# Layer 0 attention: relative values a step later, turning in 128-column units, a mask spread over query groups, and folding by half sequences

**Profile.** How to read it: one execution, slowest core, us unless ns; L and a number is a source line. 1 busy time by engine, 2 the same in 40 slices (tenths; PEclk the granted TensorE clock), 3 DMA queues, 4 the chain that set the end, 5 groups by cost and what they waited for, 6 DMA issues and landing times. The chain is left out here.

```text
span 1369.3 us, 42738 instructions
## 1 busy us (share of the span) xinstructions
PE 1089.2 (80%) x17694; PEld 864.0 (63%) x17694; DVE 843.6 (62%) x1685; ACT 695.4 (51%) x1508; POOL 521.2 (38%) x592
## 2 busy tenths in 40 slices
PE   6688888888988875578787587899986569999864
PEld 4466677667766754567676544555555458888863
DVE  4577776777777756800000176799885836666655
ACT  5444444444444435434434374677775446666544
POOL 5332243234323310067777400112110038888750
PEclk9999999999999997779999889899997689999996
DMA  7522222222221012055556620000003046666556
GB/s 204 183 48 42 36 45 43 43 41 44 46 42 35 4 10 72 1 164 161 145 159 172 180 50 1 1 1 2 1 2 86 24 134 185 184 185 180 172 158 190
DMA packets 151312, 118.90 MB, mean 87 GB/s; under 512 B 37552, under 2 KB 128912, under 8 KB 150608
## 3 DMA queue, kind: packets, MB, share of 16 engines
q1 hardware_dynamic: 142032, 97.54, 27.7%
q0 software_dynamic: 9088, 18.63, 4.7%
HBM read 98.18 MB, written 21.00 MB: 87 GB/s over the span
## 5 line engine op out<-in xcount | busy, mean ns | idle before, releaser
L1877 ACT ACTIVATE act_x_m<-ps_h_x_m,fc_bias_x_m 128x256 f32<-128x256 f32 (+1 forms) x480 | 186.2, 450 | 161.5 <-PE ps_h_x_m L1835 156.6
L1835 PE MATMUL ps_h_x_m<-x_T_x_m,fc_x_m 128*128 128x256 f32 (+1 forms) x960 | 206.8, 367 | 4.3 <-issue 1.9
L871 ACT ACTIVATE probT<-ps_t 128x512 f32<-128x512 f32 (+1 forms) x192 | 103.9, 591 | 185.3 <-PE ps_t L721 185.2
L1835 PEld LDWEIGHTS ps_h_x_m<-x_T_x_m,fc_x_m 128*128 128x128 f32 x960 | 168.2, 198 | 24.2 <-issue 3.6
L1985 POOL DMA_INDIRECT x_rows_x_m<-h_dram,token_m x142 | 140.3, 988 | 110.8 <-POOLq L1542 71.1
L1995 POOL DMA_INDIRECT y_dram<-y_x_m,dest_m x142 | 140.9, 992 | 66.0 <-issue 38.3
L1854 PE MATMUL ps_o_x_m<-proj_x_m,act_x_m 128*128 128x128 f32 x1136 | 147.2, 284 | 4.8 <-DVE act_x_m L1899 4.7
L816 DVE TENSOR_REDUCE neg_max<-ps_s 128x8 f32<-128x512 f32 (+1 forms) x64 | 95.4, 1490 | 88.6 <-PE ps_s L707 88.6
L1854 PEld LDWEIGHTS ps_o_x_m<-proj_x_m,act_x_m 128*128 128x128 f32 x1136 | 139.6, 200 | 6.0 <-DVE act_x_m L1899 5.8
L1921 DVE TENSOR_TENSOR y_x_m<-ps_o_x_m,out_rows_m 128x256 f32<-128x256 f32 (+1 forms) x40 | 15.8, 395 | 177.6 <-PE ps_o_x_m L1854 177.6
L721 PE MATMUL ps_t<-ident,prob 128*128 128x128 f32 (+1 forms) x768 | 106.3, 282 | 6.2 <-ACT probT L871 5.5
(11 more groups left out here) (297 smaller groups left out, 2012.5 us busy)
## 6 DMA issues: line engine op xcount, KB each, us to landing
q_spread<-q_dram SPq DMA_DIRECT2D x256, 64.0 KB
fc_x_m<-L_ffn_c_fc SPq DMA_DIRECT2D x40, 256.0 KB
proj_x_m<-L_ffn_c_proj SPq DMA_DIRECT2D x40, 256.0 KB
fc_x_m<-L_ffn_Wi SPq DMA_DIRECT2D x40, 256.0 KB
fc_x_m<-L_ffn_Wg SPq DMA_DIRECT2D x40, 256.0 KB
proj_x_m<-L_ffn_Wo SPq DMA_DIRECT2D x40, 256.0 KB
got_m<-y_dram SPq DMA_DIRECT2D x32, 256.0 KB, 5.2
h_dram<-h_rows_m SPq DMA_DIRECT2D x16, 256.0 KB, 2.3
```

The source lines that it names most:

```text
L871: act.activation(probT[0:ks, store(m, ch), :, (2 * j + s) % 4, :], ps_t[0:ks, t % 2, :].rearrange("p (g c) -> p g c", g=GROUPS), ACT.Copy) ...
L1835: m = pe.matmul(ps_h[:, l, g, f % 2, 0:w], fc[:, slot, l, f * P:(f + 1) * P], x_T[:, slot % 2, 0:w], start=True, stop=True)
L1877: m = act.activation(out[:, slot % 2, f, 0:w], ps_h[:, l, g, f % 2, 0:w], ACT.Tanh if l else ACT.Gelu, scale=0.5 if l else 1.0, bias=fc_bi ...
```

**Starting point.**

| | us |
|---|---|
| Median of 3 runs (lowest, highest) | 1372.63 (1371.88, 1372.93) |
| The profiled execution's own time | 1370.97 |
| Its span in the trace | 1369.3 |
| PE busy in the span | 1089.2 (80%) |
| DVE busy in the span | 843.6 (62%) |
| ACT busy in the span | 695.4 (51%) |
| POOL busy in the span | 521.2 (38%) |

**Task.**

```python
q, k, v = split(x @ Wattn + battn)               # 16 heads of 8 channels
rel = tril(idx[:, None] - idx[None, :])
rk, rv = embk[rel], embv[rel]
att = einsum('bhtd,bhsd->bhts', q, k) * scale + einsum('bhtd,tsd->bhts', q, rk)
att = where(causal, att, -inf)
att = softmax(att)
y1 = einsum('bhts,bhsd->bhtd', att, v)
y2 = einsum('bhts,tsd->bhtd', att, rv)           # relative values
y = (y1 + y2) @ Wproj + bproj
```

**Modification.**

- The relative values of step `m` are computed in step `m + 2`, no longer at the end of `m + 1`. They stand between the first and the second part of the turning of step `m + 1`; their mask on VectorE comes one step later too.
- The two halves of `prob` lie side by side, and turning goes over them in units of 128 columns: 1, 2, 3 and 4 units in the four steps (10 for a sequence, before 12). Where a unit crosses a half, ScalarE copies it in two pieces (13 copies, before 12).
- The mask reads `ps_r` with each element repeated over four query groups and writes 128x1024 elements into `rel_y` (before 128x256).
- `fold` uses one 0/1 matrix for each of four heads, in place of four by four, and runs once for each half of a sequence: 32 matmuls of 128 columns for a sequence, before 64 of 64 columns.
- The first half of the queries of a step gets scores for 32 keys fewer, all in its future.
- GpSimd builds `own_rows` and the smaller `fold` ahead of the stage.

```diff
@@ -385,12 +385,13 @@
             step(pool.tensor_copy(a.query_rows[:, :], view(a.query_ones[:, 0, 0, :], 0, [[1, P]])))
 
-            step(pool.memset(a.fold[:, :, :, :], 0.0))
-            for g in range(4):
-                m = view(a.fold[QUADRANT * g:QUADRANT * (g + 1), g, 0, :], 0, [[5 * HD, 4], [1, HD]])
-                for t in range(4):
-                    step(pool.affine_select(out=m, in_=m, compare_op=ALU.not_equal, fill=1.0, base=-HD * t,
-                                            pattern=[[0, 4], [-1, HD]], channel_multiplier=1))
+            step(pool.memset(a.own_rows[:, :], 1.0))
+            band(a.own_rows[:, :], [[-HD, 4 * 4]], HD)
+            step(pool.memset(a.fold[:, :, :], 0.0))
+            m = view(a.fold[:, 0, :], 0, [[5 * HD, 4], [1, HD]])
+            for r in range(P // HD):
+                step(pool.affine_select(out=m, in_=m, compare_op=ALU.not_equal, fill=1.0, base=-HD * r,
+                                        pattern=[[0, 4], [-1, HD]], channel_multiplier=1))
             pool.wait_ge(q_copied, 1)
@@ -586,7 +587,7 @@
         neg_max = sb("neg_max", [P, 2, GROUPS, 2])
         probT = sb("probT", [P, 3, GROUPS, 4, P])
-        rel_y = sb("rel_y", [P, 2, 2 * NB, H, 4])
+        rel_y = sb("rel_y", [P, 3, NB, H, 4 * 4])
         row_sum, row_inv = sb("row_sum", [P, 2, GROUPS, NB]), sb("row_inv", [P, 2, GROUPS, NB])
...
@@ -619,6 +621,14 @@
             return [(0, min(P, keys(m)))] + ([(1, keys(m) - P)] if keys(m) > P else [])
 
+        def units(m):
+
+            w, h = P, P // 2
+            return ([[(0, 0, h, 0, 0), (h, 0, h, 0, 1)]],
+                    [[(0, 0, w, 0, 0)], [(0, 0, w, 0, 1)]],
+                    [[(0, 0, w, 0, 0)], [(0, 0, h, 1, 0), (h, 0, h, 0, 1)], [(0, h, h, 0, 1), (h, 0, h, 1, 1)]],
+                    [[(0, 0, w, 0, 0)], [(0, 0, w, 1, 0)], [(0, 0, w, 0, 1)], [(0, 0, w, 1, 1)]])[m % NP]
+
         def store(m, ch):
@@ -626,7 +636,16 @@
 
             b, j = place(m)
-            return 12 * b + (0, 2, 4, 8)[j]
+            return 10 * b + (0, 1, 3, 6)[j]
+
+        def copies(m):
+
+            b, j = place(m)
+            return 13 * b + (0, 2, 4, 9)[j]
+
+        def copies_through(t):
+
+            return 13 * (t // 10) + (2, 3, 4, 5, 7, 9, 10, 11, 12, 13)[t % 10]
 
...
@@ -692,8 +711,9 @@
                 for s in range(2):
                     for p in range(GROUPS):
-                        pe.matmul(ps_s[:, p, s * n:(s + 1) * n], a.q_diag[rows(p), b % 2, 2 * j + s, :], a.kT[rows(p), b * T:b * T + n],
-                                  start=s == 0, stop=False, skip_group_check=True)
+                        seen = n - BLOCK * (1 - s)
+                        pe.matmul(ps_s[:, p, s * n:s * n + seen], a.q_diag[rows(p), b % 2, 2 * j + s, :],
+                                  a.kT[rows(p), b * T:b * T + seen], start=s == 0, stop=False, skip_group_check=True)
                 for p in range(GROUPS):
@@ -710,21 +730,21 @@
                 x.then_inc(score, 1)
 
-            def turn(m, s):
-                n = keys(m)
+            def turn(m, part):
+                n = len(units(m))
+                half = (n + 1) // 2
                 pe.wait_ge(expd, m + 1)
-                t = turns(m) + s * len(chunks(m))
-                for ch, ks in chunks(m):
-                    wait(pe, copied, t - 1)
+                for u in range(part * half, min(n, half + part * half)):
+                    t = turns(m) + u
+                    if t >= 2:
+                        pe.wait_ge(copied, copies_through(t - 2))
                     for p in range(GROUPS):
-                        at = s * n + ch * P
-                        x = pe.transpose(ps_t[0:ks, t % 2, p * P:(p + 1) * P], prob[:, m % 2, p, at:at + ks], k.ident[:, :])
+                        x = pe.transpose(ps_t[:, t % 2, p * P:(p + 1) * P], prob[:, m % 2, p, u * P:(u + 1) * P], k.ident[:, :])
                     x.then_inc(turned, 1)
-                    t += 1
 
             def rel_values(m):
                 b, j = place(m)
-                pe.wait_ge(copied, turns(m + 1))
+                pe.wait_ge(copied, copies(m + 1))
                 wait(pe, rel_masked, m)
...
@@ -756,16 +776,14 @@
                 x.then_inc(inv_turned, 1)
 
-            def fold(b, groups):
-                pe.wait_ge(rel_masked, NP * (b + 1))
-                for g in groups:
-                    for h in range(4):
-                        for p in range(GROUPS):
-                            x = pe.matmul(view(ps_y[rows(p), 0, :], 4 * g, [[16, 2 * NB], [1, 4]]), a.fold[:, g, h, :],
-                                          view(rel_y[:, b % 2, 0, 4 * p + h, :], 0, [[4 * H, 2 * NB], [1, 4]]),
-                                          start=False, stop=True, skip_group_check=True)
-                if groups[-1] == 3:
-                    x.then_inc(y_done, 1)
+            def fold(b, half):
+                u = 2 * b + half
+                pe.wait_ge(rel_masked, 2 * (u + 1))
+                for h in range(4):
+                    for p in range(GROUPS):
+                        x = pe.matmul(ps_y[rows(p), 0, P * half:P * (half + 1)], a.fold[:, h, :],
+                                      rel_y[:, u % 3, :, 4 * p + h, :], start=False, stop=True, skip_group_check=True)
+                x.then_inc(folded, 1)
 
@@ -778,9 +796,12 @@
                 if j == 0:
                     if b >= 2:
-                        fold(b - 2, (3,))
+                        fold(b - 2, 1)
                     if exists(m - 1):
                         turn(m - 1, 0)
+                    if exists(m - 2):
+                        rel_values(m - 2)
+                    if exists(m - 1):
                         turn(m - 1, 1)
@@ -789,10 +810,14 @@
                     if exists(m - 1):
                         turn(m - 1, 0)
-                        turn(m - 1, 1)
+                    if exists(m - 2):
+                        rel_values(m - 2)
                 elif j == 2:
                     if exists(m - 1):
                         turn(m - 1, 0)
+                    if exists(m - 2):
+                        rel_values(m - 2)
+                    if exists(m - 1):
                         turn(m - 1, 1)
@@ -801,12 +826,12 @@
                     if tail:
                         denominators(b - 1)
+                    if exists(m - 2):
+                        rel_values(m - 2)
                     if exists(m - 1):
                         turn(m - 1, 1)
                     if tail:
-                        fold(b - 1, (0, 1, 2))
-                if exists(m - 1):
-                    rel_values(m - 1)
+                        fold(b - 1, 0)
 
@@ -820,10 +845,12 @@
 
             def mask(m):
-                b, j = place(m)
+                u = m // 2
                 dve.wait_ge(rel_done, m + 1)
-                dve.tensor_tensor(rel_y[:, b % 2, 4 * j:4 * j + 4, :, :], ps_r[:, 0:T].rearrange("p (w h t) -> p w h t", w=4, h=H),
-                                  view(a.head_mask[:, :], 0, [[0, 4], [0, H], [1, 4]]), ALU.mult).then_inc(rel_masked, 1)
+                wait(dve, folded, u - 2)
+                dve.tensor_tensor(view(rel_y[:, u % 3, 4 * (m % 2), 0, :], 0, [[16, 4 * H], [4, 4], [1, 4]]),
+                                  view(ps_r[:, :], 0, [[4, 4 * H], [0, 4], [1, 4]]),
+                                  view(a.own_rows[:, :], 0, [[0, 4 * H], [4, 4], [1, 4]]), ALU.mult).then_inc(rel_masked, 1)
 
@@ -835,7 +862,7 @@
 
             def normalize(b):
-                dve.wait_ge(y_done, b + 1)
+                dve.wait_ge(folded, 2 * (b + 1))
                 dve.wait_ge(inv_turned, b + 1)
@@ -845,8 +872,8 @@
             for m in range(STEPS):
                 b, j = place(m)
-                if exists(m - 2):
-                    mask(m - 2)
+                if exists(m - 3):
+                    mask(m - 3)
                 if exists(m):
@@ -863,13 +890,14 @@
                 act.activation(p_, p_, ACT.Exp).then_inc(expd, 1)
 
-            def copy(m, s):
-                j = m % NP
-                t = turns(m) + s * len(chunks(m))
-                for ch, ks in chunks(m):
+            def copy(m):
+                j, t = m % NP, turns(m)
+                for unit in units(m):
                     act.wait_ge(turned, t + 1)
-                    act.activation(probT[0:ks, store(m, ch), :, (2 * j + s) % 4, :],
-                                   ps_t[0:ks, t % 2, :].rearrange("p (g c) -> p g c", g=GROUPS), ACT.Copy).then_inc(copied, 1)
+                    for row, to, n, ch, s in unit:
+                        act.activation(probT[to:to + n, store(m, ch), :, (2 * j + s) % 4, :],
+                                       ps_t[row:row + n, t % 2, :].rearrange("p (g c) -> p g c", g=GROUPS),
+                                       ACT.Copy).then_inc(copied, 1)
                     t += 1
@@ -882,8 +910,7 @@
                 b, j = place(m)
                 if exists(m - 1):
-                    copy(m - 1, 0)
```

(11 more changed lines are left out.)

**Forecast.** TensorE and VectorE in lockstep were taken as the bound, with limits of 24.5 and 24.2 us per sequence; settling at 25.4 us saves 1.3 us times 16, 20 us, giving 1353 us, range 1338 to 1369.

**After the run.** The edit saved 2.8% of the run time.

The changed kernel takes 1331.91 us (median of ten runs), the kernel before 1371.7 us on the same chips. The ratio is 0.9716, 95% interval 0.9676 to 0.9756: 39 us less. The forecast was 1353 us, so the direction was right and the gain was twice as large as forecast.

What follows compares the result with a forecast made beforehand.

Steps and rivals of the forecast that it cites:

- Fold and score columns I count as nothing: On TensorE in the attention stage: the changed fold and the fewer score columns were given no gain or cost.
- TensorE alone would allow 26.7 - 2.2 = 24.5 us: TensorE's limit per sequence: 26.7 us less 1.1 us of turning and 1.1 us of waiting for ScalarE.
- The relative values also no longer wait for ScalarE's last copy: On TensorE: a turning unit now covers this wait, 15.9 us in about 14 sequences, 1.1 us each.
- Two turning units fewer, 1.1 us: On TensorE: two of twelve turning units per sequence removed, eight transposes of 0.139 us, 1.1 us.
- VectorE alone would allow 24.2 us: VectorE's limit per sequence: 26.7 us less 5.7 us of waits for scores plus 3.2 us for the longer mask.
- above both limits, at 25.4 us: Sequence time expected from the uneven meeting of TensorE's and VectorE's limits: 1.3 us less per sequence.
- The mask's price: On VectorE: mask grows from 256 to 1024 elements per partition, 0.42 us plus 0.8 us per step.
- In the two long steps VectorE becomes the limit, in the two short ones TensorE gains: Steps with 2048- and 1536-element reduces: 0.99 us of VectorE slack against 0.8 us more; TensorE gains in the other two.
- The way to the other side: Mask ahead of each reduce: its 3.2 us eat TensorE's gain and 0.5 us per sequence more, 1380 us; slower given 0.08.

**Why the direction was right and the size was wrong.**

The main cause of the 39 us is that TensorE stopped standing idle for two things. Its stalls for instructions ("issue" in its list of waits) fell from 2.15 to 0.40 us per sequence of four steps, 28 us over 16 sequences, and its waits for ScalarE's copies from 1.34 us to nothing, 21 us. The work that fell away is worth 1.1 us per sequence, and against that TensorE waits 1.25 us more for VectorE's subtraction. Beside the forecast's terms, in us per sequence (measured: mean of sequences 2 to 14):

| | before | after | change | forecast |
|---|---|---|---|---|
| TensorE busy | 23.47 | 22.39 | -1.08 | -1.1 |
| stalls for instructions | 2.15 | 0.40 | -1.75 | 0 |
| waits for ScalarE | 1.34 | 0 | -1.34 | -1.1 |
| waits for VectorE | 0.27 | 1.52 | +1.25 | +0.9 |
| sequence | 27.22 | 24.33 | -2.89 | -1.3 |

The forecast's +0.9 is the distance from TensorE's limit, 24.5 us, to the 25.4 us at which the sequence was to settle. Three of the four terms came out near their size and together give the forecast gain; the whole excess is the stalls.

- **"Fold and score columns I count as nothing", and "TensorE alone would allow 26.7 - 2.2 = 24.5 us".** This is the step that failed. The fold was compared by its columns, and the limit of 24.5 us carried the 2.15 us of stalls on as if they were work. But the new fold has half as many matmuls, each twice as long, and the stalls depend on how fast instructions are used up. With the fold matmuls of the changed kernel split in two and nothing else touched, 14 us were lost (ratio to before 0.9817 against 0.9716) and the stalls rose from 0.40 to 1.17 us per sequence. With the new mask and fold put alone into the kernel before, it got 15 us faster although VectorE had more to do. The profile before had shown the stalls: "issue" stood first in TensorE's list of waits, 25.9 us in 300.
- **"The relative values also no longer wait for ScalarE's last copy", 1.1 us per sequence.** Right, and measured at 1.34 us, of which 0.3 us are waits of the turning that the forecast didn't count. With that move made alone the kernel before took 0.9808 of its time, 26 us less: more than the wait, because the instruction stalls halved too (2.15 to 1.13 us). That they did so because transposes now stand between runs of short matmuls fits the lengths of such runs given below, but no experiment shows it by itself.
- **Two turning units fewer, 1.1 us.** The sum is right partly by luck: the transposes gave 0.8 us, the rest came from the scores, the values and the fold.
- **"VectorE alone would allow 24.2 us", and a sequence "above both limits, at 25.4 us".** The mask's price was right: 1.20 us where 0.42 + 0.8 was forecast. The limit was not: from the sequence only the waits for scores were taken off, and VectorE also waited 1.0 us per sequence for the relative values. It was busy for 20.17 us per sequence before and 22.93 after. That the sequence ended at 24.33 us, beside the forecast's 24.2, is an accident. With VectorE's row sums over half of the columns in the changed kernel, 2.6 us less for it per sequence, the time was 0.9731 of before against 0.9716: no gain within the interval of 0.007. And with the old mask and fold put back, 3.1 us less for VectorE, it was slower, 0.9798.
- **In the two long steps VectorE becomes the limit, in the two short ones TensorE gains.** Right for one step of the four. After the 2048-element reduce TensorE now waits 1.19 us for the subtraction; it waits as long with half of the row sums, so VectorE's other work isn't what sets it. The step with the 1536-element reduce is the one in which VectorE still waited for the scores in all 13 sequences. The reduces of 512 and 1024 elements hardly wait any more (in none and in 2 of 13 sequences), so that mask and row sums do delay them; but what half of the row sums gave back there, 0.8 us in the step before the 512-element reduce, was lost in the steps behind it.
- **The way to the other side, every step VectorE's.** It didn't happen. With the long mask and the new fold alone, TensorE's waits for VectorE grew by 0.3 us per sequence, not by 3.2.

The stalls are waits for the next block of instructions. In all eight kernels traced (before, after and six variants) they lie 126 to 128 matmuls apart or a multiple of about 127, and end 1.2 to 1.9 us after a packet of 16.4 KB has landed on the instruction queue; packets never followed each other in less than 3.2 us. In a run of short matmuls one takes about 17 ns (the 96 of the old fold 1.55 us), so 127 of them are used up in 2 to 3 us; a transpose takes 0.139 us. The longest run of short matmuls, with no transposes or values between, orders the kernels roughly: 276 in a row gave 2.15 and 1.66 us per sequence, 212 gave 0.91 to 1.46, and 148 gave 0.40 and 0.64. Leaving out the other DMA traffic took away at most a quarter. What sets the 3.2 us is open. So is what the 128-column units and the shorter scores are worth by themselves: added to the later place alone they moved the ratio from 0.9808 to 0.9798, less than the intervals.

**What to carry to other kernels.**

Take the "issue" rows of the critical engine as a cost of their own, and count instructions beside columns: where TensorE runs hundreds of matmuls of some 17 ns in a row, half as many of twice the length can win time that no busy time shows (14 us here for the fold alone). Long matmuls put between short ones probably do the same. To check what an "issue" row is, count the matmuls from stall to stall and look for the packets of the instruction queue. Work on another engine that runs while TensorE makes the next scores costs little until it delays a step that nothing later makes good. When a price on the second engine comes out right and the total doesn't, lighten that engine in an experiment before calling it the limit.

**What was not expected of the hardware.**

- The stalls of TensorE fell at distances of about 127 matmuls or a multiple of it, and one packet of 16.4 KB on the instruction queue stands for 128 matmuls with their weight loads (nine packets fewer for 1152 matmuls fewer). A stall of the kernel before took up to 2.5 us.
- TensorE went on 1.2 to 1.9 us after a packet had landed, in all 155 stalls of the eight traces, and no two packets started less than 3.2 us apart, while 127 short matmuls took 2.37 us.
- They were not mainly a matter of DMA load: with the other traffic down from some 40 to near 0 GB/s, 1.66 of 2.15 us per sequence remained.
- 64 fold matmul records of 128 columns do the work of 128 of 64 columns in the same busy time (26.8 us for 768 records, 12 sequences, after; 25.3 us for 1408 records, 11 sequences, before: 2.2 and 2.3 us each): the longer ones cost TensorE nothing and spare it the instructions. In the changed kernel with its fold split the 128 records took 2.5 us per sequence.
